# The first four tiles of x on ScalarE's DMA queue beside SyncE's

**Trace summary.** How to read it: one execution, slowest core, us unless ns; L and a number is a source line. 1 busy time by engine, 2 the same in 40 slices (tenths; PEclk the granted TensorE clock), 3 DMA queues, 4 the chain that set the end, 5 groups by cost and what they waited for, 6 DMA issues and landing times.

```text
span 123.5 us, 3459 instructions
## 1 busy us (share of the span) xinstructions
PE 109.6 (89%) x1415; PEld 89.7 (73%) x1415; DVE 99.5 (81%) x190; ACT 62.7 (51%) x224; POOL 7.3 (6%) x30
## 2 busy tenths in 40 slices
PE   3949998999999999999999999999999999998200
PEld 3747775888888898788878887888788888586100
DVE  0969997989999999999999999999970587112690
ACT  4778989989924793571280640913707451200000
POOL 7300750000000000000000000000000000000000
PEclk9985999999999999999999999999999999999955
DMA  3999252699930018000000000000000000000197
GB/s 94 351 361 372 75 132 48 135 332 396 392 115 0 0 18 327 5 0 5 0 0 0 5 3 5 0 0 5 3 5 0 3 0 5 5 0 5 44 363 273
DMA packets 6379, 11.99 MB, mean 97 GB/s; under 512 B 453, under 2 KB 1093, under 8 KB 6362
## 3 DMA queue, kind: packets, MB, share of 16 engines
q1 hardware_dynamic: 6170, 11.17, 26.1%
q0 software_dynamic: 192, 0.59, 1.9%
HBM read 9.66 MB, written 2.10 MB: 95 GB/s over the span
## 4 chain that ended last, share of the span: by engine, by line
PE 78%; DMA 9%; DVE 6%; issue 2%; SPq 1%; ACT 1%; POOL 1%; DVEq 0%; POOLq 0%
PE ps_a L960 16%; PE ps_g L910 14%; PE ps_g L977 13%; PE ps_g L979 12%; PE ps_g L978 12%; DMA w_W<-in_L_gnn_W_dram 4%; DMA words<-in_dst_dram,start 4%; DVE xn L683 3%; PE ps_m L1100 2%; PE ps_m L904 1%; POOL words L290 1%; PE ps_g L1100 1%; PE ps_m L1000 1%; PE ps_a L969 1%; PE ps_a L886 1%
## 5 line engine op out<-in xcount | busy, mean ns | idle before, releaser
L439 DVE TENSOR_TENSOR oh_lo<-iota,pairs 128x3072 f16<-128x3072 f16 x16 | 28.0, 1748 | 0.0
L977 PE MATMUL ps_g<-sup_hi,at_hi 128*128 128x512 f32 x64 | 26.1, 407 | 0.0
L979 PE MATMUL ps_g<-sup_hi,at_lo 128*128 128x512 f32 x64 | 25.0, 391 | 0.0
L978 PE MATMUL ps_g<-sup_lo,at_hi 128*128 128x512 f32 x64 | 24.9, 389 | 0.0
L960 PEld LDWEIGHTS ps_a<-words,oh_lo 128*128 128x128 f16 x768 | 20.6, 96 | 4.0 <-issue 4.0
L960 PE MATMUL ps_a<-words,oh_lo 128*128 128x48 f16 (+1 forms) x768 | 22.1, 183 | 0.2 <-issue 0.2
L754 ACT ACTIVATE h<-ps_g,w_unscale 128x512 f32<-128x512 f32 x8 | 5.5, 688 | 29.9 <-PE ps_g L979 29.9
L735 ACT ACTIVATE at_hi<-ps_a 128x128 fp32r<-128x128 f32 x64 | 16.6, 289 | 1.2 <-PE ps_a L960 1.2
L484 DVE TENSOR_TENSOR words<-oh_se,w_de 128x1536 f16<-128x1536 f16 x16 | 15.2, 948 | 0.0
L735 ACT ACTIVATION_READ_ACCUMULATOR at_hi<-ps_a 128x1 f32 x64 | 14.2, 222 | 0.0
L979 PEld LDWEIGHTS ps_g<-sup_hi,at_lo 128*128 128x128 f32 x64 | 12.0, 188 | 2.7
(11 more groups left out here) (148 smaller groups left out, 145.2 us busy)
## 6 DMA issues: line engine op xcount, KB each, us to landing
w_gW<-in_L_gnn_gW_dram SPq DMA_DIRECT2D x3, 1024.0 KB, 5.3
out_dram<-xn SPq DMA_DIRECT2D x7, 256.0 KB, 2.4
xn<-in_x_dram SPq DMA_DIRECT2D x3, 512.0 KB, 7.2
w_W<-in_L_gnn_W_dram SPq DMA_DIRECT2D x2, 512.0 KB, 4.7
w_W<-in_L_gnn_W_dram SPq DMA_DIRECT2D x1, 1024.0 KB
w_W<-in_L_gnn_gWs_dram SPq DMA_DIRECT2D x1, 1024.0 KB, 12.6
xn<-in_x_dram SPq DMA_DIRECT2D x2, 256.0 KB, 4.2
b_sb<-in_L_gnn_b_dram SPq DMA_DIRECT2D x1, 256.0 KB, 7.8
```

The costliest lines, as they stand in the source:

```text
L439: v.tensor_tensor(oh_lo[:, b].rearrange("p c (k two) -> p c k two", two=2), in_pairs(iota_16[:, :]).broadcast_to([P, HC, P // 2, 2]), cols ...
L977: mm(o, at_hi[:, par, s, :], sup_hi[:, s, :], start=False, stop=False, skip_group_check=True)
L978: mm(o, at_hi[:, par, s, :], sup_lo[:, s, :], start=False, stop=False, skip_group_check=True)
L979: last = mm(o, at_lo[:, par, s, :], sup_hi[:, s, :], start=False, stop=s == MT - 1, skip_group_check=True)
```

**Old kernel.**

| what | value |
|---|---|
| time, median of 3 runs | 124.39 us (124.38 to 125.62) |
| the profiled execution: time / span | 125.26 us / 123.5 us |
| TensorE, matmul | 109.6 us busy (89% of the span) |
| VectorE | 99.5 us (81%) |
| ScalarE | 62.7 us (51%) |
| GpSimd | 7.3 us (6%) |
| DMA queues | 11.99 MB, mean 97 GB/s |
| mean granted TensorE clock | 0.963 |

**Reference program.**

```python
def reference(x, src, dst, edge_weight, ...):
    h = maximum(layernorm(x), 0)
    def gcn(h, W, b, act):                   # adj_vals is edge_weight; all edges are used
        support = h @ W
        msg = adj_vals[:, None] * support[src]
        return act(segment_sum(msg, dst, num_segments=N) + b)
    h = gcn(h, W0, b0, relu)
    h = gcn(h, W1, b1, identity)
    pooled = mean over all nodes of h        # one graph
    g = sigmoid(pooled)                      # one row for all nodes
    z = relu(g @ gW1 + gb1); z = relu(z @ gW2 + gb2); z = relu(z @ gW3 + gb3)
    return x + z + (g @ gWs + gbs)
```

**Modification.** Tiles 0 to 3 of x (0, 1, and 2 with 3) are issued by ScalarE, as its first instructions. SyncE issues the destinations, the two halves of W0, the edges' weights, then tiles 4 to 7 of x and b0. The tiles, the semaphores and all work on the data are the same. No new function is called.

```diff
+        xv = x.rearrange("(m p) d -> p m d", p=P)
         block = ctx.enter_context(nc.Block())
         NCONST = 8
 
         @block.sync
         def _(sp):
             sp.dma_start(dst_flat[:, :], dst[0:E].rearrange("(p e) -> p e", p=P)).then_inc(s_dst, 16)
-            xv = x.rearrange("(m p) d -> p m d", p=P)
             wv = W0.rearrange("(f p) d -> p f d", p=P)
-            sp.dma_start(xn[:, 0, :], xv[:, 0, :]).then_inc(s_x[0], 16)
             sp.dma_start(w_sb["W0"][:, 0:2, :], wv[:, 0:2, :]).then_inc(s_w0, 16)
             sp.dma_start(w_sb["W0"][:, 2:4, :], wv[:, 2:4, :]).then_inc(s_w0b, 16)
-            sp.dma_start(xn[:, 1, :], xv[:, 1, :]).then_inc(s_x[1], 16)
             sp.dma_start(w_flat[:, :], edge_weight[0:E].rearrange("(p e) -> p e", p=P)).then_inc(s_wf, 16)
-            for m in range(2, MT, 2):
+            for m in range(4, MT, 2):
                 sp.dma_start(xn[:, m:m + 2, :], xv[:, m:m + 2, :]).then_inc(s_x[m // 2 + 1], 16)
...
         # ScalarE
+            act.dma_start(xn[:, 0, :], xv[:, 0, :]).then_inc(s_x[0], 16)
+            act.dma_start(xn[:, 1, :], xv[:, 1, :]).then_inc(s_x[1], 16)
+            act.dma_start(xn[:, 2:4, :], xv[:, 2:4, :]).then_inc(s_x[2], 16)
             act.wait_ge(s_const, NCONST)
             a.activation(std[0:1, 0:1], ones_16[0:1, 0:1], ACT.Sqrt).then_inc(s_sums, 1)
             act.wait_ge(s_ident, 5)
```

**Estimate beforehand.** It took the kernel to be bound, where the change acts, by a chain from W0's second half through `start` and the gather, not by one busy engine; 124.39 + 1.3 us for W0's later landing gave 125.7 us, between 124.4 and 126.9.

**After the run.** The edit cost 1.1% of the run time.

| | before | after |
|---|---|---|
| time, median | 124.91 us (4 runs) | 126.08 us (4 runs, 125.57 to 126.89) |
| profiled execution: time / span | 125.26 / 123.5 us | 126.22 / 124.4 us |
| mean granted TensorE clock | 0.963 | 0.945 |

The ratio is 1.0108 (95% interval 1.0057 to 1.0158). A second measurement of the same kernel gave 1.0086 (1.0049 to 1.0123). The change makes the kernel about 1% slower.

The account below looks back on a forecast made before the run.

Parts of the forecast that it names:

- two landings, 1.1 and 1.8 us late: W0's last byte: 1.8 us late by the old slices (about 9.4 us), 1.1 us at a steady 400 GB/s from 3 us.
- Bytes beside W0: Loads: with evenly shared queues W0 has 1.05 MB of x beside it, ending at 2.23 MB instead of 1.44 MB.
- 1.25 us: W0's landing: time from the slices reaching its last byte (about 6.35 us) to landing (7.60 us), assumed the same after.
- Tile 1 earlier, worth nothing: VectorE: its 0.94 us wait for tile 1, until 8.31 us, is not in the chain.
- ScalarE's issues, hidden: ScalarE's start: three issues, about 1.3 us ahead of its first work, should fit in the wait for x.
- How the delay reaches the end: TensorE waits until 20.42 us behind the gather, then is nearly always busy, so a delay of `start` arrives in full.
- the chain of the kernel before: W0's second half 7.60 us, ScalarE's h0 8.26, TensorE's order test, VectorE's `start` 11.80, gather of destinations landing 19.32 us.

**Why the prediction was right.**

The forecast was a slowdown of 1.3 us, to 125.7 us. The medians differ by 1.17 us (124.91 to 126.08 us). The 1.3 us was picked between two landings, 1.1 and 1.8 us late, so part of the closeness is luck.

**Main cause.** The second half of W0 lands 1.1 to 1.3 us later (at 8.7 and 8.87 us in the two profiles of the change, 7.60 us before), since tiles 0 to 3 of x now run beside it on a second queue, where before tile 1 and tiles 2 and 3 came behind it. ScalarE converts it at 8.88 instead of 7.63 us, TensorE's first products with W0 start at 10.05 instead of 8.80 us, and from there TensorE's work follows nearly without a gap until beyond 100 us. With tiles 2 and 3 alone back behind W0, W0 lands in time (7.33 us) and the ratio is 1.0002 (0.9954 to 1.0049). With everything on one queue and only W0's second half moved two places back, it is 1.0 us late and the ratio is 1.0133 (1.0064 to 1.0203). The first run shows that the loss goes with the late landing, the second that the late landing makes it with no second queue. How much of the delay arrives depends on TensorE's rate, which is half behind its wait for W0: with 14 products on constants in that wait the changed kernel came down from 1.0086 to 1.0025 of before.

**Bytes beside W0: right, the time behind them too long.** The prediction let the two queues share the engines evenly, so that W0's last byte comes at 2.23 MB and not at 1.44 MB, and forecast a landing at 9.4 us, or 0.7 us sooner if the rate rose to 400 GB/s. It landed at 8.87 us, between the two. The slices after reach 2.23 MB at about 8.1 us, where the slices before would have done so at 8.6 us, as forecast with the earlier issue. But the landing came 0.75 us behind that and not 1.25 us, and in the three other profiles with these loads 0.5 to 1.0 us behind: the 1.25 us was that of one execution. By the Trainium skill, page DMA: Bandwidth & Descriptors, section Issuing engines are not separate DMA queues, loads issued by several engines run on the same 16 DMA engines and interleave, and only issue time is saved. The trace agrees that time was gained at the issue alone: the issue of W0's second half came 0.47 us earlier and its landing 1.27 us later.

**Tile 1 earlier, worth nothing: right.** VectorE's wait of 0.94 us for tile 1 is gone (its statistics start at 8.06 us with no wait), and the kernel is slower. That wait was beside the chain.

**ScalarE's issues, hidden: right.** Three issues of 0.40 to 0.49 us and a table load of 1.28 us that now starts at 2.19 instead of 0.76 us cost nothing: ScalarE's first work on tile 0 starts at 3.92 us, at 4.03 before. They took up the wait of 0.54 us that it had there.

**How the delay reaches the end: right in size, wrong in its way.** The prediction followed the chain of the kernel before through `start` and the gather of destinations, for which TensorE waited until 20.42 us. In that one execution the gather took 5.14 us from issue to landing; in the seven other profiles of this study it took 3.2 to 3.7 us, and its landing was in the chain of none. After the change VectorE takes the gathered destinations at 20.26 us without a wait, though `start` was written 1.13 us later. The path that carries the delay is TensorE's own: transposes and products of tiles 0 and 1, one behind the other from W0's landing on. The delay is nearly the same on both ways (1.13 us for `start`, 1.14 us for the products of tile 2 in the second profile of the change), which is why the size came out. Whether the slow gather is part of why that profiled execution (125.26 us) was above the first median (124.39 us) is not shown.

**Not foreseen.** Tile 0 beside them makes the first load of the destinations land at 3.7 instead of 2.9 us. This costs nothing: with tiles 2 and 3 put back on SyncE's queue they still land at 3.8 us and the ratio is 1.0002. And TensorE's rate behind its wait for W0 is half, before as well as after: its first two products with W0 take 1.22 us in both, and 0.73 us where 14 products on constants, whose result nobody uses, filled the wait ahead of them. Before, this costs next to nothing: ScalarE must wait for tiles 4 and 5 of x (landed at about 11.4 us) ahead of h0 of tile 1, and has it at 12.00 us, when TensorE's slow transposes are just done. With 17 such products in the kernel before, TensorE waited 0.73 us for ScalarE instead, and the ratio was 0.9979 (0.9947 to 1.0011). After, W0 is late and tiles 4 and 5 no longer hold ScalarE; ScalarE waits 0.30 us for those transposes, and the half rate costs about 0.6 us. Filling the wait with the 14 brought the changed kernel from 1.0086 to 1.0025 (0.9991 to 1.0060) of before, though W0 was 1.7 us late in the profile of that run. So the delay of W0 reaches the end in full, as forecast, because TensorE is slow behind it; at full rate some 0.5 us of it would go into the time for which ScalarE waited before, an estimate from that profile (1.7 us late at W0, 1.16 us at the products of tile 2). It is read from the profiles: a filling that fits the kernel before, with no product held back, was not timed.

**What to carry to other kernels.**

- A second queue does not add rate where one already keeps the DMA engines busy; it changes whose bytes run beside whose. Add up the bytes that pass until the load which is waited for last is complete, and put behind it what is wanted later (here 0.52 MB put back was enough).
- A wait that disappears is a gain only if it was in the chain. And one profile's chain can hold a wait that other executions do not have (here one slow gather): look at the second-longest path too before a delay is followed along the first.
- The same slow stretch of an engine can cost nothing in one kernel and half a per cent in the next, if a change takes away the wait of another engine that hid it.

**What the runs showed of the hardware.**

- Two queues, issued by ScalarE and SyncE, shared the engines about evenly in this kernel: 1.05 MB of x on one, issued from 0.76 us, were landed at 9.1 us (1.67 + 7.4), and the 1.18 MB up to W0's end on the other at 8.87 us.
- TensorE ran at half rate where the granted clock reads 1.00: the two first products took 1.22 us in the second profile of the change and 0.73 us where 14 products on constants ran ahead of them, both with 1.00 in the profile. In the profile before, where 0.50 is recorded, they took the same 1.22 us. The Trainium skill, page TensorE: Matmul & The Clock Gate, section Seeing it yourself, warns that the recorded clock events have been unreliable; here the durations showed what the record did not. Where TensorE's wait before them was 0.36 or 0.45 us the two products took 0.73 us, where it was 0.92 to 2.09 us they took 1.22 us. The length of the wait is not the whole of it: in the profile with 0.92 us the four transposes ahead of the wait were slow already (1.09 us; 0.64 us in the profile before).
- The same gather took 5.14 us in one execution and 3.2 to 3.7 us in the others.
